# Two orders of the twelve products of a unit, and the place of the wait for the adjacency's low half

### What does this kernel compute?

```python
# layer 0
d = (sum(adj, -1) + 1e-5) ** -0.5
x = layernorm(x + (d[:, :, None] * adj * d[:, None, :]) @ (x @ W0) + bias0)
# layer 1
agg = epsilon * x + adj @ x                       # (2048 x 2048) @ (2048 x 256)
h = silu(rmsnorm(agg @ W1 + b1) * rms_weight)     # 1024 wide
x = layernorm(x + h @ W2 + b2)
```

### Which lines change?

The eight products of a unit with the adjacency's high half are taken first, then the four with its low half. Ahead of the eight stands a wait for the high half, and the wait for the low half now stands ahead of the four. The number and the shapes of the products are the same, and so is the place at which the unit is given back.

```diff
+                        pe.wait_ge(hi_ready, b * UNITS + c * UPC + u + 1)
+                        if c % NJ == 0:
+                            pe.wait_ge(feat_lo, b * 2 * NT + c // NJ * NT + UT * (u + 1))
+                        hi, lo = ring_view(unit_hi, b, c, u), ring_view(unit_lo, b, c, u)
+                        outs = [agg_ps[c % 2][ob][:, :] for ob in range(DK)]
+                        for tt in range(UT):
+                            t = UT * u + tt
+                            for ob in range(DK):
+                                for part_of in range(2):
+                                    pe.matmul(outs[ob], feat[:, t, part_of, ob * P:(ob + 1) * P], hi[:, tt, :],
+                                              start=(t == 0 and part_of == 0), stop=False)
                         n = c * UPC + u + 1
                         if pool_splits(c, u):
                             pe.wait_ge(pool_lo, b * POOL_TOTAL + pool_units(n))
                         else:
                             pe.wait_ge(dve_lo, b * (UNITS - POOL_TOTAL) + n - pool_units(n))
-                        if c % NJ == 0:
-                            pe.wait_ge(feat_lo, b * 2 * NT + c // NJ * NT + UT * (u + 1))
-                        hi, lo = ring_view(unit_hi, b, c, u), ring_view(unit_lo, b, c, u)
                         for tt in range(UT):
                             t = UT * u + tt
                             for ob in range(DK):
-                                out = agg_ps[c % 2][ob][:, :]
-                                f_hi = feat[:, t, 0, ob * P:(ob + 1) * P]
-                                f_lo = feat[:, t, 1, ob * P:(ob + 1) * P]
-                                pe.matmul(out, f_hi, hi[:, tt, :], start=(t == 0), stop=False)
-                                pe.matmul(out, f_hi, lo[:, tt, :], start=False, stop=False)
-                                last = pe.matmul(out, f_lo, hi[:, tt, :], start=False, stop=(t == NT - 1))
+                                last = pe.matmul(outs[ob], feat[:, t, 0, ob * P:(ob + 1) * P], lo[:, tt, :],
+                                                 start=False, stop=(t == NT - 1))
                         last.then_inc(unit_free, 1)
```

### Where does the old version spend its time?

The page is one execution under the profiler, slowest core; times in us unless marked ns, Lnnn a source line. Parts: engine busy times, 40 slices in busy tenths (PEclk is TensorE's granted clock), DMA queues, the critical chain, the costliest instruction groups (busy, mean ns, idle before and its releaser), DMA issues. The chain is left out here.

```text
span 2453.1 us, 32243 instructions
## 1 busy us (share of the span) xinstructions
PE 2287.4 (93%) x11024; PEld 1917.2 (78%) x11024; DVE 1893.4 (77%) x2899; ACT 1611.2 (66%) x2621; POOL 1097.6 (45%) x811
## 2 busy tenths in 40 slices
PE   0499999999999999999999999988999999999997
PEld 0388788788878878878878878866888888888886
DVE  3577777777767777687677777546999999999997
ACT  4557656646746755755846754436888888888884
POOL 0233333334333334244243243335767676676763
PEclk9999999999999999999999999998999999999998
DMA  9658957957956965975975971110222121212211
GB/s 198 125 123 192 209 131 186 225 128 173 222 133 153 230 145 138 235 163 133 229 170 138 216 175 44 69 54 35 65 65 76 55 78 53 78 53 78 60 54 52
DMA packets 170660, 315.18 MB, mean 128 GB/s; under 512 B 30464, under 2 KB 81152, under 8 KB 163328
## 3 DMA queue, kind: packets, MB, share of 16 engines
q1 hardware_dynamic: 165888, 296.34, 51.4%
q10 hardware_dynamic: 4608, 16.78, 1.8%
HBM read 262.68 MB, written 50.33 MB: 128 GB/s over the span
## 5 line engine op out<-in xcount | busy, mean ns | idle before, releaser
L922 PE MATMUL bank<-unit_hi,feat 128*128 128x512 f32 x2048 | 804.9, 393 | 30.4 <-DVE unit_lo L722 26.9
L540 ACT CAST unit_hi<-at 128x1024 fp32r<-128x1024 f32 x512 | 535.7, 1048 | 431.2 <-PE bank L924 430.1
L923 PE MATMUL bank<-unit_lo,feat 128*128 128x512 f32 x2048 | 800.8, 391 | 0.0
L924 PE MATMUL bank<-unit_hi,feat 128*128 128x512 f32 x2048 | 800.3, 391 | 0.0
L722 DVE TENSOR_TENSOR unit_lo<-at,unit_hi 128x1024 fp32r<-128x1024 f32 x368 | 472.7, 1290 | 287.6 <-ACT unit_hi L540 285.8
L643 POOL TENSOR_TENSOR unit_lo<-at,unit_hi 128x1024 fp32r<-128x1024 f32 x144 | 359.7, 2498 | 742.8 <-ACT unit_hi L540 742.8
L922 PEld LDWEIGHTS bank<-unit_hi,feat 128*128 128x128 f32 x2048 | 386.7, 189 | 118.3 <-DVE unit_lo L722 24.5
L924 PEld LDWEIGHTS bank<-unit_hi,feat 128*128 128x128 f32 x2048 | 386.6, 189 | 81.6
L923 PEld LDWEIGHTS bank<-unit_lo,feat 128*128 128x128 f32 x2048 | 386.9, 189 | 78.6
L1320 PE MATMUL bank<-w2s,s_hi 128*128 128x512 f32 x1024 | 364.5, 400 | 3.6 <-DVE out L1211 3.6
L1137 POOL TENSOR_TENSOR sum_sq<-sum_sq,sq 128x512 f32<-128x512 f32 x224 | 293.1, 1308 | 78.9 <-ACT sq L1103 38.6
(11 more groups left out here) (96 smaller groups left out, 3024.4 us busy)
## 6 DMA issues: line engine op xcount, KB each, us to landing
sum_rows<-adj SPq DMA_DIRECT2D x400, 256.0 KB, 5.0
third<-adj SPq DMA_DIRECT2D x148, 256.0 KB, 6.5
x_rows<-adj SPq DMA_DIRECT2D x148, 256.0 KB, 6.2
feat_x<-x SPq DMA_DIRECT2D x256, 64.0 KB, 5.0
third<-x SPq DMA_DIRECT2D x512, 32.0 KB, 3.8
x_scratch<-x SPq DMA_DIRECT2D x32, 512.0 KB, 6.2
agg_scratch<-agg_rows ACTq DMA_DIRECT2D x32, 512.0 KB, 6.5
agg_raw<-agg_scratch SPq DMA_DIRECT2D x32, 512.0 KB, 4.2
```

The costliest lines, as they stand in the source:

```text
L540: act.copy(ring_view(unit_hi, b, c, u), at_unit(c, u)).then_inc(hi_ready, 1)
L922: pe.matmul(out, f_hi, hi[:, tt, :], start=(t == 0), stop=False)
L923: pe.matmul(out, f_hi, lo[:, tt, :], start=False, stop=False)
L924: last = pe.matmul(out, f_lo, hi[:, tt, :], start=False, stop=(t == NT - 1))
```

### How long did it take before?

| | before |
|---|---|
| median of three runs | 2453.89 us |
| the profiled execution's own time | 2454.93 us |
| its span in the profile | 2453.1 us |
| TensorE busy | 2287.4 us (93%) |
| VectorE busy | 1893.4 us (77%) |
| ScalarE busy | 1611.2 us (66%) |
| GpSimd busy | 1097.6 us (45%) |
| one product of a unit, mean of its record | 0.39 us |

### What happened to the run time?

The kernel needs nearly the same time, 0.33% less.

The changed kernel took 2445.11 us (median of seven runs, 2443.33 to 2448.72), the kernel before 2451.8 us beside it; the ratio is 0.9967 with a 95% interval of 0.9957 to 0.9977. It is faster by about a third of a per cent (6.7 us between the medians, some 8 us by the ratio), where 17 us were forecast. The time lies inside the forecast range.

A forecast was written before the change was run, and what follows sets the result against it. The prediction took TensorE's stream of products in the two aggregations as the bound; 8 x 1.9 = 15 us for the batches plus 2 to 3 us for two other waits gave about 17 us, so 2437 us, between 2430 and 2447.

The forecast's parts named there:

- 17 us were forecast: Whole kernel: 15 us from eight batches plus 2 to 3 us from the other two waits, all on TensorE's path.
- What bounds the kernel, and what the change removes: Both aggregations: TensorE bounds at 2.72 us a unit; its first-product waits for low halves, 26.9 and 3.5 us, can go.
- the eight products with the high half would cover the low half's lateness: In each waiting unit: 1.8 us of products against a low half trailing by about 1.5 us (VectorE), over 2.5 us (GpSimd).
- the product stream would stay even: TensorE, units without waits: the new order changes nothing; number and shape of products and weight loads stay.
- The case for a slower kernel, a hole in each unit: All 512 units: second wait or bank order breaks the flow; 0.07 us a unit costs 36 us, about 2473 us; slower 0.04.
- a pair of neighbours in the fifth column block of all eight batches: Fifth column block, each batch: unit 6, cast behind the last normalised features, and unit 7, split by GpSimd, hold most waits.
- a wait of 2.1 us loses 1.5 us: VectorE's low-half waits: each of about 2.1 us loses some 1.5 us, from a 1.29 us subtraction and the gap before it.
- GpSimd's waits, and with them 0.4 us a batch, are all on TensorE's path: Unit 7, fifth column block: the short waits for GpSimd lose nearly all of 0.4 us, on TensorE's path.
- the sum: Whole kernel: 8 x 1.9 = 15 us for the batches plus 2 to 3 us for two other waits, about 17 us.
- 15 us for the batches: Paired units in eight batches: 8 x 1.9 = 15 us gained, from 1.5 us (VectorE) and 0.4 us (GpSimd) each.
- 2 to 3 us for the rest: The other two waits, outside the eight batches' pairs: 2 to 3 us gained; the long wait loses at most 1.8 us.

### Why the change gained less than half of the forecast

**What bounds the kernel, and what the change removes: right.** TensorE's stream of products is the bound. The forecast said that the eight products with the high half would cover the low half's lateness, and that the product stream would stay even. Both held: the waits for low halves fell from 30.4 to 2.6 us, TensorE's busy time stayed (2287.4 and 2286.8 us), and the second wait in each of the 512 units cost nothing that shows: a unit where nothing is late takes 2.72 us in both kernels. The case for a slower kernel, a hole in each unit, did not come.

**Where the stalls are: wrong.** The forecast took them to be a pair of neighbours in the fifth column block of all eight batches, behind the last normalised features. They are two units in different places, seven times: one in the seventh unit of a batch's last block (GpSimd, 0.36 us), and one six units later, in the fifth unit of the next batch's first block (about 2 us). The forecast took the place from the code; the start times behind the waits tell the true one.

**The main cause of the gain.** It is one unit in each of seven batches, the fifth of the first column block, whose cast was late because a feature load was late. TensorE no longer waits there from the end of the cast to the end of the low half, 1.26 us each time (in the second batch before, the cast ended at 298.94 us, the low half at 300.20 us). These are the cast, the subtraction and TensorE's first product of that unit in the kernel before:

```profile
297.92 1.03 ACT L540 CAST unit_hi<-at 128x1024 fp32r<-128x1024 f32 x1
298.97 1.22 DVE L722 TENSOR_TENSOR unit_lo<-at,unit_hi 128x1024 fp32r<-128x1024 f32 x1 [0.45 <-ACT unit_hi L540]
300.25 0.50 PE L922 MATMUL bank<-unit_hi,feat 128*128 128x512 f32 x1 [2.02 <-DVE unit_lo L722]
```

Seven times make 8.8 us. With the new order in that unit alone the kernel took 2446.84 us against 2453.91 us, ratio 0.9968, where the whole change has 0.9967.

**The step that failed first: a wait of 2.1 us loses 1.5 us.** It loses 1.26 us, since the low half follows the cast at once. The forecast put the subtraction at its mean of 1.29 us (it takes 1.22 us there) and added idle time of VectorE ahead of it. But that idle time, 0.42 us in a steady unit, runs while the cast is still at work: there too the cast ends at 903.57 us, the subtraction starts at 903.61 us, and the low half trails the cast by 1.26 us.

**The step that failed most: GpSimd's waits, and with them 0.4 us a batch, are all on TensorE's path.** They are not, as long as the feature load sets when the stalled unit starts. That load's chain begins with the last product of the fifth unit of a batch's last block (call it the anchor), two units ahead of GpSimd's wait, and runs beside TensorE: two subtractions, four feature splits and a transpose on VectorE, then four adjacency loads and the feature load in SyncE's queue, then ScalarE. With the new order everywhere but in the stalled unit GpSimd's waits vanished, the stall grew from 15.8 to 24.0 us in sum, and the time rose to 2464.48 us, ratio 1.0036 (at a mean granted clock of 0.982 to 0.986, against 0.987 to 0.989 in the kernel before). With the load issued ahead of the adjacency loads, which removes the stall, the same waits were worth 7 x 0.70 = 4.9 us.

**What the sum left out: things that the earlier arrival brings.** In the profiled execution of the changed kernel the feature loads landed later after the anchor, 137.56 us in sum against 134.42 us: 3.1 us of the 8.8 us lost. It comes with GpSimd's waits being gone: with the new order in the stalled unit alone, where these waits stay, the sum is about 134.9 us, and with the new order everywhere else about 137.8 us. The four adjacency issues ahead of them took longer in most batches (2.14 us after against 1.74 us before at the end of the first batch). That they collide with ScalarE's store of the finished block, which is now issued earlier too, is possible and was not tried. And the stretches from stall to next anchor grew by 2.3 us in sum. Most of that is TensorE's clock: the seven stalled units took 25.5 us before and 27.2 us after, 1.7 us more. Here are five-microsecond windows from each of the seven stalled units in the changed kernel (busy time and count of each engine, granted clock, DMA):

```profile
297.00:302.00 5.00, 4.48 (x20) 3.72 (x21) 4.55 (x6) 4.92 (x8) 2.52 (x2) 1.00 0.88 182
487.00:492.00 5.00, 4.55 (x13) 3.60 (x14) 4.57 (x5) 3.91 (x7) 2.49 (x1) 0.66 0.82 169
679.00:684.00 5.00, 4.83 (x14) 3.91 (x15) 4.85 (x5) 3.81 (x8) 2.48 (x1) 0.66 0.72 155
871.00:876.00 5.00, 4.91 (x12) 3.86 (x13) 4.93 (x5) 3.54 (x7) 2.50 (x1) 0.50 0.54 115
1064.00:1069.00 5.00, 4.58 (x13) 3.63 (x14) 4.60 (x5) 3.87 (x7) 2.49 (x1) 0.66 0.60 126
1255.00:1260.00 5.00, 4.67 (x20) 3.86 (x21) 4.69 (x5) 4.73 (x8) 2.71 (x2) 1.00 0.77 160
1445.00:1450.00 5.00, 4.83 (x21) 4.03 (x22) 4.86 (x5) 4.56 (x8) 2.87 (x2) 1.00 0.79 162
```

In four of the seven, TensorE stood for part of the window at the lower of its two levels (1.2 instead of 2.4 GHz), and only 12 to 14 products fit where 20 or 21 did. In the kernel before it was three of seven. In the kernel with the new order in the stalled unit alone, whose waits there were 0.80 to 1.84 us, it was none; two of its windows:

```profile
299.00:304.00 5.00, 3.89 (x16) 2.89 (x17) 4.55 (x6) 5.00 (x8) 2.50 (x1) 1.00 0.93 195
871.00:876.00 5.00, 4.25 (x17) 3.22 (x18) 4.76 (x5) 4.66 (x8) 2.76 (x2) 1.00 0.58 129
```

**The sum as it was.** From the two profiled executions (2453.1 and 2446.0 us): 1.35 us at the very first unit, whose products began at 96.01 instead of 97.36 us; 5.7 us on the ways from anchor to stalled unit (8.8 less 3.1); 2.3 us lost between the stalls; 1.6 us gained in the last batch; 0.8 us in the remaining stretches. That is 7.1 us, where the forecast had 15 us for the batches and 2 to 3 us for the rest. The rest was sized right; the batches gave a quarter. Of their 15 us, 3.2 went because the hand-over saves 1.26 instead of 1.5 us, and in seven batches instead of eight; 3.2 because GpSimd's waits were not on the path; 3.1 to the later load; 2.3 to the longer stretches behind the stalls. That the time still lies in the forecast range is owed to the range's width: its slow end of 2447 us leaves room for a gain of 7 us, and the sum behind its middle was more than twice too large.

### What carries over to other kernels?

A wait is worth what the next wait on the same engine leaves of it: before adding up waits, place each by its start time, follow what released it back to the point where the chain leaves the bound engine, and leave out every wait between that point and the chain's end, for as long as the chain sets that end. What ended a wait last (here a subtraction of 1.2 us) is often the last link of a chain with an early and cheap cause, here one load behind a blocked one in an in-order queue: moving that issue ahead gave 23.5 us with the old order of products and cured the stall that the change only shortened. A shortening of work ahead of an unmoved stall can also cost time, by a longer wait and the lower clock that can follow it.

### What did the runs show of the hardware that was not expected?

One queue held a ready transfer back. The products that last use the feature tiles' place ended by about 281.2 us in the kernel before, and the load into it was issued at 289.36 us, because the issue ahead of it waited for a transpose that ended at 287.55 us. Put ahead, the load was issued 5.9 to 7.1 us after the anchor instead of 11.3 to 12.4 us. The Trainium skill, page "DMA: Bandwidth & Descriptors", section "Anatomy of one DMA — SWDGE (gpsimd) path", says that DMA engines do not wait on semaphores and that such a wait happens on the issuing sequencer before dispatch; the rows of SyncE's queue agree.

A subtraction on VectorE took 3.00 us at 277.94 us, while GpSimd's own subtraction ran from 277.45 to 279.86 us, and 1.21 us at 282.45 us, after it. Both stand in the chain of the stall. The Trainium skill, page "GPSIMD Engine Reference", section "1. Specifications", lists GpSimd's SBUF interfaces as shared with VectorE, with contention for VectorE's instructions that have two SBUF inputs, as this one has; the two rows agree, and no run here takes GpSimd's part away to show it alone. It can also go the other way: in the kernel before, VectorE's subtraction at 199.46 us took 1.22 us, and it was GpSimd's, begun at 199.43 us, that took 3.50 us instead of some 2.4 us.

In the kernels before and after, the granted clock fell to its lower level behind stalls of 2.00 to 2.94 us in the fifth unit of a batch's first block, and a unit that takes 2.85 us behind such a stall then took 4.3 to 5.3 us. It did not fall behind each of them: 2.02 and 2.15 us in the kernel before passed without, and so did 3.01, 3.10 and 3.13 us in the kernel with the new order everywhere but in that unit. So a stall can cost more than its length, and its length alone does not tell whether it will.
